# GpSimd's products u times B in the state space loop: pairs of states, one ring slot at a time

## The chip, the cores and the metric

The kernel runs on one core of one Trainium2 chip. The metric is the device time of one launch in microseconds (us); for the kernel before it is the median of three runs.

## The reference, cut to what matters

A decoder of two layers with six sublayers runs over x of 4 batches, 512 positions and 512 features. The fourth sublayer is a state space layer; 1,024 channels have 16 states each, and the heart of it is a recurrence over the 512 positions:

```python
dt = jax.nn.softplus(jnp.einsum('blr,dr->bld', dt_in, Wdt) + bdt)     # then (b, d, l)
A = -jnp.exp(A_log)                                                   # (1024, 16)
dA = jnp.exp(A[None, :, None, :] * dt[:, :, :, None])
dBu = dt[:, :, :, None] * Bm[:, None, :, :] * hs[:, :, :, None]
def step(h, inp):                      # scanned over the positions
    dA_t, dBu_t, C_t = inp
    h = dA_t * h + dBu_t
    y = jnp.einsum('bdn,bn->bd', h, C_t)
    return (h, y)
y = (y + hs * D) * silu(gate)
```

## The kernel before

The sublayers run one after another, each over all four batches; the names of this stage begin with `mb_`. All data are 32-bit floats. For each batch b the stage projects and convolves the rows into `hs` (8 tiles d of 128 channels, 512 positions), makes `dt`, spreads the rows of B and C over all partitions (`bcs`), and then goes through the loop that matters here. It has NU = 64 units: 8 tiles d (called channels below) by PU = 8 pairs j of states, unit k = 8 d + j. For each unit:

- ScalarE makes dA = exp(A dt) for both states into PSUM, two activations (L1314), into one of two places.
- GpSimd makes u = dt times hs once for each d (L1240, two places), and u times B for *two* units at once, 4 states (L1249, the quad q = units 2q and 2q + 1), into two neighbouring slots of `ring`, which has SLOTS = 6 slots of two states each.
- VectorE runs the scan along the positions (L1428). For j = 0, 2, 4 it leaves the result in the ring slot, and GpSimd multiplies it by C there (L1258, the weighting). For the other five pairs the scan goes to PSUM and VectorE multiplies by C itself and writes the slot (L1434).
- TensorE adds the weighted states up with an identity matrix in PSUM (L1397, four instructions for a unit), which sets the slot free (`summed`).

Every engine works through its list in order, and the engines meet only at semaphores. GpSimd's list is: quad q; after the third quad of a channel, u of the next channel; then the weightings of quad q - 1. TensorE's list has, between the sums, the gate products of this batch (L1348) and, in the first four channels of batches 1 to 3, the output products of the batch before (L1355), in three parts ahead of the sums of j = 2, 3 and 4. VectorE adds such an output tile to the residual after scan j = 6 (L1444), finishes a channel (L1438) after scan j = 2 of the next, and in batches 0 to 2 takes the layer norm statistics of the next batch in channel 5 after scan j = 4, and normalises its rows (L121, L124, four instructions) in channel 6 after scan j = 6. The next batch's first transposes and projections follow when the last channel is finished.

A quad waits until its two slots are free: `summed` has to reach 2q + 2 - 6 units of the batch.

Of the kernel before, what the change touches and what calls it, by code (L numbers as in the profile page):

```python
# [13 lines left out]
ALU = mybir.AluOpType  # L14
# [8 lines left out]
P = 128  # L23
B, T, H = 4, 512, 512
# [1042 lines left out]
DI, NS, RK, KC = 1024, 16, 128, 4  # L1067
DC = DI // P
# [15 lines left out]
SLOTS = 6  # L1084
POOL_UNITS = (0, 2, 4)


def mamba(nc, ps, ident, eps, x_in, x_out, dram):


    with ExitStack() as ctx:
        st = Stage(nc, ctx, "mb")
        xT = st.sb("xT", [P, HC, T])
        ring = st.sb("ring", [P, SLOTS, 2, T])
# [11 lines left out]
        bcs = st.sb("bcs", [P, 2 * NS, T])  # L1106
        bc_rows = nc.dram_tensor("bc_rows", (B, 2 * NS, T), F32, kind="Internal").ap()
        dt = st.sb("dt", [P, DC, T])
        u = st.sb("u", [P, 2, T])
# [24 lines left out]
        bcs_in = [st.sem(f"bcs_in{g}") for g in range(NS // 4)]  # L1134
        da_cleared = st.sem("da_cleared")
        db_ready = st.sem("db_ready")
        da_ready = st.sem("da_ready")
        scanned = st.sem("scanned")
        weighted_v, weighted_p = st.sem("weighted_v"), st.sem("weighted_p")
        summed = st.sem("summed")  # L1140
# [4 lines left out]
        PU = NS // 2  # L1145
        NU = DC * PU
        NP, NV = len(POOL_UNITS), PU - len(POOL_UNITS)

        def weighted_before(k, pool_side):
            return sum((j % PU in POOL_UNITS) == pool_side for j in range(k))  # L1150

        def slot(k):
            return ring[:, k % SLOTS, :, :]

        def da(k):
            return ps[:, 2 + 2 * (k % 2):4 + 2 * (k % 2), :]

        def gate(b, d, n=1):
            s = (DC * b + d) % GS
            return gates[:, s:s + n, :]  # L1160
# [74 lines left out]
        @block.gpsimd  # L1235
        def _(pool):
            def batch(b):
                def times_hs(d):
                    pool.wait_ge(dt_ready, 1 + 2 * b + 2)
                    pool.tensor_tensor(u[:, d % 2, :], dt[:, d, :], hs[:, d, :], ALU.mult).then_inc(u_ready, 1)  # L1240

                def times_b(q):
                    d, g = q // 4, q % 4
                    if d == 0:
                        pool.wait_ge(bcs_in[g], 1 + 32 * (b + 1))
                    pool.wait_ge(u_ready, 1 + DC * b + d + 1)
                    pool.wait_ge(summed, 1 + NU * b + max(2 * q + 2 - SLOTS, 0))
                    s = 2 * q % SLOTS
                    pool.tensor_tensor(ring[:, s:s + 2, :, :].rearrange("p s n t -> p (s n) t"),  # L1249
                                       u[:, d % 2, :].rearrange("p (a t) -> p a t", a=1).to_broadcast([P, 4, T]),  # L1250
                                       bcs[:, 4 * g:4 * g + 4, :], ALU.mult).then_inc(db_ready, 1)

                def times_c(q):
                    for k in (2 * q, 2 * q + 1):
                        if k % PU in POOL_UNITS:
                            n = NS + 2 * (k % PU)
                            pool.wait_ge(scanned, 1 + NU * b + k + 1)
                            pool.tensor_tensor(slot(k), slot(k), bcs[:, n:n + 2, :], ALU.mult).then_inc(weighted_p, 1)  # L1258

                pool.wait_ge(bcs_in[0], 1 + 32 * (b + 1))  # L1260
                times_hs(0)
                for q in range(NU // 2):
                    times_b(q)
                    if q % 4 == 2 and q // 4 + 1 < DC:
                        times_hs(q // 4 + 1)
                    if q:
                        times_c(q - 1)
                times_c(NU // 2 - 1)
                pool.wait_ge(gate_ready, 1 + 2 * b + 1)
                pool.wait_ge(y_read, 1 + DC * b + 4)  # L1270
                pool.tensor_tensor(gate(b, 0, 4), gate(b, 0, 4), hs[:, 0:4, :], ALU.mult).then_inc(yg_p, 1)

            for b in range(B):
                batch(b)
# [138 lines left out]
        def _(dve):  # L1413
# [4 lines left out]
            def by_vector(k):  # L1418
                return k % PU not in POOL_UNITS

            def scan(b, k):
                dve.wait_ge(da_ready, 1 + NU * b + k + 1)
                dve.wait_ge(db_ready, 1 + NU // 2 * b + k // 2 + 1)
                if by_vector(k):
                    dve.wait_ge(weighted_v, 1 + NV * DC * b + weighted_before(k, False))
                db = slot(k).rearrange("p n t -> p (n t)")
                h = ps[:, 6:8, :].rearrange("p n t -> p (n t)") if by_vector(k) else db
                dve.tensor_tensor_scan(h, da(k).rearrange("p n t -> p (n t)"), db, 0.0,  # L1428
                                       ALU.mult, ALU.add).then_inc(scanned, 1)

            def times_c(b, k):
                n = NS + 2 * (k % PU)
                dve.wait_ge(scanned, 1 + NU * b + k + 1)
                dve.tensor_tensor(slot(k), ps[:, 6:8, :], bcs[:, n:n + 2, :], ALU.mult).then_inc(weighted_v, 1)  # L1434
# [19 lines left out]
            def batch(b):  # L1454
# [22 lines left out]
                for k in range(NU):  # L1477
                    d, j = k // PU, k % PU
                    if waiting is not None and by_vector(k):
                        times_c(b, waiting)  # L1480
                        waiting = None
                    scan(b, k)
                    if waiting is not None:
                        times_c(b, waiting)
                    waiting = k if by_vector(k) else None
                    if b and j == 6 and d < TT:
                        add(b - 1, d)
                    if j == 2 and d:
                        finish(b, d - 1)
                    if b + 1 < B and (d, j) == (5, 4):  # L1490
                        statistics(b + 1)
                    if b + 1 < B and (d, j) == (6, 6):
                        normalise(b + 1)
# [1247 lines left out]
```

## Time and profile before

| | |
|---|---|
| median of 3 runs | 5206.32 us (5201.21 to 5211.01) |
| the profiled execution | 5206.59 us, span of its trace 5204.8 us |
| TensorE matmul busy | 4278.0 us, 82% |
| VectorE busy | 2908.2 us, 56% |
| ScalarE busy | 1871.0 us, 36% |
| GpSimd busy | 1567.6 us, 30% |
| mean granted TensorE clock | 0.921 of full speed |
| the state space loops of the four batches | from 1098.8 to 2246 us of the span, with the projections between them |

PE is TensorE, PEld its weight loads, DVE VectorE, ACT ScalarE, POOL GpSimd and SPq the DMA queue. A busy share is an average over six stages with different limits, so it doesn't say what sets the state space loop. In a timeline row the number in brackets is the idle time of the engine ahead of the instruction, and behind the arrow stands what ended it. A reported duration can reach past the start of the next instruction of the same engine; the distance between starts is then what an instruction takes of the engine.

### The profile page before, as it was taken

To read this page: it belongs to the slowest core of one execution; us is meant where nothing else is said; L and a number is where in the kernel's file an instruction comes from. 1 tells how busy PE (TensorE), PEld (TensorE's weight loads), DVE (VectorE), ACT (ScalarE), POOL (GpSimd) and SP (SyncE) were. 2 spreads that over 40 slices of the span, in tenths; PEclk is the share of its full clock that TensorE was granted. 3 is DMA by queue.
4 is the path that set the end of the run, shared out by engine and by line. 5 is a ranking of instruction groups with operands and counts; after the bars stand their busy time and mean duration, and the time that the engine had idled before them with its cause. 6 is when DMAs were issued, how large, how long until landed. Compare 5 with 4: busy or idle time off the path is not lost. (4 is left out here: it accounts for less than half of the span.)

```text
span 5204.8 us, 51119 instructions
## 1 busy us (share of the span) xinstructions
PE 4278.0 (82%) x13851; PEld 2177.7 (42%) x13852; DVE 2908.2 (56%) x4202; ACT 1871.0 (36%) x3150; POOL 1567.6 (30%) x1192
## 2 busy tenths in 40 slices
PE   7997634567688777869999998999994689999996
PEld 3443212222233232334544554554553455555553
DVE  7783588569597795946536536545545822222222
ACT  3442356343433443424524524534531012222221
POOL 0100000059394884920000000000000556666663
PEclk9998867789899898989999999999996799999998
DMA  2115201220201102030010010000003068888866
GB/s 98 48 57 184 103 8 41 79 86 8 98 23 48 66 15 88 14 136 9 1 49 9 1 41 17 1 33 17 1 1 146 1 166 191 205 203 201 192 134 160
DMA packets 202705, 386.99 MB, mean 74 GB/s; under 512 B 13856, under 2 KB 82080, under 8 KB 195744
## 3 DMA queue, kind: packets, MB, share of 16 engines
q1 hardware_dynamic: 159520, 284.13, 16.0%
q0 software_dynamic: 43008, 100.69, 9.8%
q8 instruction: 88, 1.44, 0.1%
q14 instruction: 89, 0.73, 0.0%
HBM read 287.25 MB, written 97.52 MB: 74 GB/s over the span
## 5 line engine op out<-in xcount | busy, mean ns | idle before, releaser
L1397 PE MATMUL ps<-mb_ring,ident 128*128 128x512 f32 x1024 | 520.0, 643 | 281.9 <-POOL mb_ring L1258 216.7
L2055 POOL TENSOR_SCALAR rt_at_row<-rt_count,rt_slot_row 128x128 f32<-128x128 f32 x128 | 83.1, 667 | 1851.9 <-DVE rt_entry L2323 1850.5
L1249 POOL TENSOR_TENSOR mb_ring<-mb_u,mb_bcs 128x2048 f32<-128x2048 f32 x128 | 578.5, 4528 | 22.9 <-PE ps L1397 21.9
L2578 PE MATMUL ps<-sp_w_gu,sp_xgT 128*128 x1536 | 529.8, 488 | 2.0 <-SPq L2449 1.4
L1314 ACT ACTIVATE ps<-mb_dt,mb_neg_a 128x511 f32<-128x511 f32 x512 | 329.6, 681 | 436.9 <-DVE ps L1428 347.4
L1397 PEld LDWEIGHTS ps<-mb_ring,ident 128*128 128x128 f32 x1024 | 198.0, 203 | 586.8 <-issue 418.2
L1651 ACT ACTIVATE ca_prob<-ps,ca_ntop,ca_q_scale 128x640 f32<-128x640 f32 (+3 forms) x256 | 267.4, 1044 | 418.1 <-DVE ca_ntop L1861 336.5
L1774 PE MATMUL ps<-ca_pT,ca_v 128*128 128x512 f32 (+3 forms) x1024 | 410.9, 525 | 0.6 <-ACT ca_pT L1662 0.5
L1428 DVE TENSOR_TENSOR_SCAN ps<-ps,mb_ring 128x1024 f32<-128x1024 f32 x160 | 367.4, 2296 | 21.9 <-POOL mb_ring L1249 3.6
L2596 PE MATMUL ps<-sp_w_d,sp_hidT 96*128 x768 | 361.2, 593 | 0.0
L2507 POOL DMA_INDIRECT out_rows<-sp_y,sp_out_idx x192 | 308.1, 1605 | 174.5 <-POOL sp_out_idx L2501 163.1
L2628 DVE TENSOR_TENSOR sp_hid<-ps,sp_act_g 128x192 f32<-128x192 f32 x192 | 68.7, 358 | 500.8 <-ACT sp_act_g L2538 500.8
L2578 PEld LDWEIGHTS ps<-sp_w_gu,sp_xgT 128*128 128x128 f32 x1536 | 278.0, 191 | 157.0 <-issue 5.2
L1857 DVE TENSOR_REDUCE ca_top<-ps 128x1 f32<-128x640 f32 (+3 forms) x256 | 261.4, 1021 | 79.3 <-PE ps L1754 79.1
L2620 DVE TENSOR_SCALAR sp_y<-ps,ex_slot_share 128x512 f32<-128x512 f32 x192 | 144.2, 751 | 258.5 <-PE ps L2596 239.7
L2529 ACT ACTIVATE sp_xgT<-ps 128x512 f32<-128x512 f32 x192 | 114.6, 597 | 472.7 <-PE ps L2567 472.6
L1749 PE MATMUL ps<-ca_kT,ca_qT 128*128 128x512 f32 x512 | 263.7, 597 | 3.9 <-ACT ca_kT L1643 3.9
L1732 PE MATMUL ps<-ca_wq,ca_xT 128*128 128x512 f32 x512 | 233.6, 601 | 13.5 <-issue 11.6
L1764 PE MATMUL ps<-ident,ca_prob 128*128 128x128 f32 x1664 | 225.8, 274 | 22.6 <-DVE ca_prob L1870 22.6
L1764 PEld LDWEIGHTS ps<-ident,ca_prob 128*128 128x128 f32 x1664 | 195.1, 141 | 113.2 <-issue 83.5
L1428 DVE TENSOR_TENSOR_SCAN mb_ring<-ps,mb_ring 128x1024 f32<-128x1024 f32 x96 | 218.7, 2278 | 41.4 <-POOL mb_ring L1249 32.6
L2496 POOL DMA_INDIRECT sp_xg<-xn_rows,sp_idx x192 | 193.6, 1009 | 155.1 <-POOL sp_idx L2492 146.1
(400 smaller groups left out, 7372.0 us busy)
## 6 DMA issues: line engine op xcount, KB each, us to landing
sp_w_gu<-in_guT SPq DMA_DIRECT2D x64, 768.0 KB, 6.6
mb_bcs<-bc_rows SPq DMA_DIRECT2D x32, 1024.0 KB, 11.7
sp_w_d<-in_downT SPq DMA_DIRECT2D x64, 384.0 KB, 8.2
mb_w_in<-in_WinT SPq DMA_DIRECT2D x64, 256.0 KB, 2.6
ctx_kv<-tm_kv SPq DMA_DIRECT2D x32, 256.0 KB, 2.1
sp_parts<-out_rows SPq DMA_DIRECT2D x8, 1024.0 KB, 7.5
tm_x_rows<-in_x SPq DMA_DIRECT2D x4, 1024.0 KB, 5.2
tm_ctxT<-in_ctxT SPq DMA_DIRECT2D x4, 1024.0 KB, 5.8
```

The lines of the kernel that those rows point to most:

```text
L1249: pool.tensor_tensor(ring[:, s:s + 2, :, :].rearrange("p s n t -> p (s n) t"), u[:, d % 2, :].rearrange("p (a t) -> p a t", a=1).to_broadc ...
L1314: last = act.activation(da(k)[:, i, 1:], dt[:, d, 1:], ACT.Exp, scale=neg_a[:, d, 2 * j + i:2 * j + i + 1])
L1397: last = pe.matmul(ps[:, d % 2, :], ident, slot(k)[:, i, :], start=(j == 0 and i == 0), stop=(j == PU - 1 and i == 1))
L1428: dve.tensor_tensor_scan(h, da(k).rearrange("p n t -> p (n t)"), db, 0.0, ALU.mult, ALU.add).then_inc(scanned, 1)
L1651: act.activation(prob[:, k % 2, 0:w], ps[:, 2 * (k % 2):2 * (k % 2) + 2, :].rearrange("p a n -> p (a n)")[:, 0:w], ACT.Exp, bias=ntop[:, k ...
L1749: pe.matmul(ps[:, 2 * (k % 2), :], q, kT[:, h // HG, 0:MEM], start=True, stop=True)
L1764: last = pe.transpose(ps[:, 4 + half, a * P:(a + 1) * P], prob[:, k % 2, m * P:(m + 1) * P], ident)
L1774: last = pe.matmul(ps[:, 6 + h % 2, s0:T], v[:, m, h // HG * DH:(h // HG + 1) * DH], pT[h % 2][:, m, s0:T], start=(m == 0), stop=(m == KT ...
L1857: own.inc(dve.tensor_reduce(top[:, k % 2:k % 2 + 1], ps[:, 2 * (k % 2):2 * (k % 2) + 2, :].rearrange("p a n -> p (a n)")[:, 0:w], AX.X, AL ...
L2507: pool.indirect_dma_start(out_rows[s % ACCS], bass.IndirectOffsetOnAxis(ap=out_idx[s][:, 0:1], axis=0), y[s][:, :], None, compute_op=ALU.a ...
L2578: last = pe.matmul(ps[:, 2 + s % 2, 0:2 * FI], xgT[:, s % 2, c, :], w_gu[:, w * HC + c, :], start=(c == 0), stop=(c == HC - 1))
L2596: last = pe.matmul(ps[:, 6 + s % 2, :], hidT[:, s % 2, a, :], w_d[:, w * 2 + a, :], start=(a == 0), stop=(a == 1))
```

## The change

GpSimd makes u times B for one unit (2 states, 1,024 elements a partition) instead of for a quad (4 states, 2,048 elements). Each such product waits for its own slot alone: `summed` has to reach k + 1 - 6 for unit k. `db_ready` counts units instead of quads, and VectorE's scan waits for its own unit. The order of GpSimd's list is now: product of unit k; after the product of j = 5, u of the next channel; then the weighting of unit k - 2. The number of products rises from 32 to 64 a batch. Nothing else is changed.

```diff
-                def times_b(q):
-                    d, g = q // 4, q % 4
+                def times_b(k):
+                    d, j = k // PU, k % PU
                     if d == 0:
-                        pool.wait_ge(bcs_in[g], 1 + 32 * (b + 1))
+                        pool.wait_ge(bcs_in[j // 2], 1 + 32 * (b + 1))
                     pool.wait_ge(u_ready, 1 + DC * b + d + 1)
-                    pool.wait_ge(summed, 1 + NU * b + max(2 * q + 2 - SLOTS, 0))
-                    s = 2 * q % SLOTS
-                    pool.tensor_tensor(ring[:, s:s + 2, :, :].rearrange("p s n t -> p (s n) t"),
-                                       u[:, d % 2, :].rearrange("p (a t) -> p a t", a=1).to_broadcast([P, 4, T]),
-                                       bcs[:, 4 * g:4 * g + 4, :], ALU.mult).then_inc(db_ready, 1)
-
-                def times_c(q):
-                    for k in (2 * q, 2 * q + 1):
-                        if k % PU in POOL_UNITS:
-                            n = NS + 2 * (k % PU)
-                            pool.wait_ge(scanned, 1 + NU * b + k + 1)
-                            pool.tensor_tensor(slot(k), slot(k), bcs[:, n:n + 2, :], ALU.mult).then_inc(weighted_p, 1)
+                    pool.wait_ge(summed, 1 + NU * b + max(k + 1 - SLOTS, 0))
+                    pool.tensor_tensor(slot(k), u[:, d % 2, :].rearrange("p (a t) -> p a t", a=1).to_broadcast([P, 2, T]),
+                                       bcs[:, 2 * j:2 * j + 2, :], ALU.mult).then_inc(db_ready, 1)
+
+                def times_c(k):
+                    if k % PU in POOL_UNITS:
+                        n = NS + 2 * (k % PU)
+                        pool.wait_ge(scanned, 1 + NU * b + k + 1)
+                        pool.tensor_tensor(slot(k), slot(k), bcs[:, n:n + 2, :], ALU.mult).then_inc(weighted_p, 1)
...
-                for q in range(NU // 2):
-                    times_b(q)
-                    if q % 4 == 2 and q // 4 + 1 < DC:
-                        times_hs(q // 4 + 1)
-                    if q:
-                        times_c(q - 1)
-                times_c(NU // 2 - 1)
+                for k in range(NU):
+                    times_b(k)
+                    if k % PU == 5 and k // PU + 1 < DC:
+                        times_hs(k // PU + 1)
+                    if k >= 2:
+                        times_c(k - 2)
+                for k in (NU - 2, NU - 1):
+                    times_c(k)
...
-                dve.wait_ge(db_ready, 1 + NU // 2 * b + k // 2 + 1)
+                dve.wait_ge(db_ready, 1 + NU * b + k + 1)
```

## Rows read from the trace of the kernel before

**Rows 1.** The page's first part: busy us, share and instructions of each engine.

```profile
PE 4278.0 (82%) x13851; PEld 2177.7 (42%) x13852; DVE 2908.2 (56%) x4202; ACT 1871.0 (36%) x3150; POOL 1567.6 (30%) x1192
```

**Rows 2.** Groups by line: out<-in, count, busy us, mean ns, idle time before.

```profile
L1249 POOL TENSOR_TENSOR mb_ring<-mb_u,mb_bcs 128x2048 f32<-128x2048 f32 x128 | 578.5, 4528 | 22.9 <-PE ps L1397 21.9
...
L1428 DVE TENSOR_TENSOR_SCAN ps<-ps,mb_ring 128x1024 f32<-128x1024 f32 x160 | 367.4, 2296 | 21.9 <-POOL mb_ring L1249 3.6 <-ACT ps L1314 2.7
...
L1258 POOL TENSOR_TENSOR mb_ring<-mb_ring,mb_bcs 128x1024 f32<-128x1024 f32 x96 | 226.0, 2355 | 21.0 <-DVE mb_ring L1428 21.0
...
L1434 DVE TENSOR_TENSOR mb_ring<-ps,mb_bcs 128x1024 f32<-128x1024 f32 x160 | 193.5, 1209 | 1.8
...
L1240 POOL TENSOR_TENSOR mb_u<-mb_dt,mb_hs 128x512 f32<-128x512 f32 x32 | 40.6, 1268 | 357.7 <-DVE mb_dt L1472 357.7
```

**Rows 3.** Timeline of GpSimd, channel 1 of batch 0.

```profile
1124.73 9.01 POOL L1249 TENSOR_TENSOR mb_ring<-mb_u,mb_bcs 128x2048 f32<-128x2048 f32 x2
1133.68 2.36 POOL L1258 TENSOR_TENSOR mb_ring<-mb_ring,mb_bcs 128x1024 f32<-128x1024 f32 x1
...
1140.47 1.26 POOL L1240 TENSOR_TENSOR mb_u<-mb_dt,mb_hs 128x512 f32<-128x512 f32 x1
1141.69 2.35 POOL L1258 TENSOR_TENSOR mb_ring<-mb_ring,mb_bcs 128x1024 f32<-128x1024 f32 x1
...
1150.76 9.02 POOL L1249 TENSOR_TENSOR mb_ring<-mb_u,mb_bcs 128x2048 f32<-128x2048 f32 x2
```

**Rows 4.** Timeline of VectorE, channel 1 of batch 1.

```profile
1436.04 2.26 DVE L1428 TENSOR_TENSOR_SCAN mb_ring<-ps,mb_ring 128x1024 f32<-128x1024 f32 x1
...
1442.21 2.29 DVE L1428 TENSOR_TENSOR_SCAN mb_ring<-ps,mb_ring 128x1024 f32<-128x1024 f32 x1 [0.36 <-ACT ps L1314]
...
1451.90 2.30 DVE L1428 TENSOR_TENSOR_SCAN ps<-ps,mb_ring 128x1024 f32<-128x1024 f32 x1
...
1455.59 2.30 DVE L1428 TENSOR_TENSOR_SCAN ps<-ps,mb_ring 128x1024 f32<-128x1024 f32 x1
1459.28 0.69 DVE L1444 TENSOR_TENSOR mb_x<-ps,mb_x 128x512 f32<-128x512 f32 x1 [1.39 <-PE ps L1355]
...
1461.23 2.30 DVE L1428 TENSOR_TENSOR_SCAN ps<-ps,mb_ring 128x1024 f32<-128x1024 f32 x1
```

**Rows 5.** Timeline of GpSimd and TensorE in the same channel.

```profile
1435.35 4.53 POOL L1249 TENSOR_TENSOR mb_ring<-mb_u,mb_bcs 128x2048 f32<-128x2048 f32 x1 [1.22 <-PE ps L1397]
...
1450.32 1.98 PE L1397 MATMUL ps<-mb_ring,ident 128*128 128x512 f32 x4 [0.95 <-POOL mb_ring L1258]
...
1462.75 4.52 POOL L1249 TENSOR_TENSOR mb_ring<-mb_u,mb_bcs 128x2048 f32<-128x2048 f32 x1 [1.22 <-PE ps L1397]
```

**Rows 6.** Timeline of batch 0: first products, first scan, and the normalisation.

```profile
1098.76 8.95 POOL L1249 TENSOR_TENSOR mb_ring<-mb_u,mb_bcs 128x2048 f32<-128x2048 f32 x2
...
1103.38 2.29 DVE L1428 TENSOR_TENSOR_SCAN mb_ring<-ps,mb_ring 128x1024 f32<-128x1024 f32 x1 [6.17 <-POOL mb_ring L1249]
...
1282.06 9.16 POOL L1249 TENSOR_TENSOR mb_ring<-mb_u,mb_bcs 128x2048 f32<-128x2048 f32 x2
...
1283.19 9.22 DVE L124 TENSOR_SCALAR mb_ln_xn<-mb_ln_xn,mb_ln_mv,mb_ln_rstd 128x512 f32<-128x512 f32 x4
...
1286.78 4.72 DVE L124 TENSOR_SCALAR mb_ln_xn<-mb_ln_xn,mb_ln_mv,mb_ln_rstd 128x512 f32<-128x512 f32 x1
```

**Rows 7.** Timeline: first products and normalisation of batch 1, then batch 3.

```profile
1403.61 8.95 POOL L1249 TENSOR_TENSOR mb_ring<-mb_u,mb_bcs 128x2048 f32<-128x2048 f32 x2
...
1593.28 9.22 DVE L124 TENSOR_SCALAR mb_ln_xn<-mb_ln_xn,mb_ln_mv,mb_ln_rstd 128x512 f32<-128x512 f32 x4
...
2024.69 8.95 POOL L1249 TENSOR_TENSOR mb_ring<-mb_u,mb_bcs 128x2048 f32<-128x2048 f32 x2
...
2240.22 2.30 DVE L1428 TENSOR_TENSOR_SCAN ps<-ps,mb_ring 128x1024 f32<-128x1024 f32 x1
```

**Rows 8.** Windows: a stretch, its length, busy us of each engine, granted clock.

```profile
1435.35:1462.75 27.40, 24.80 (x57) 10.39 (x56) 25.09 (x16) 10.80 (x17) 26.15 (x8) 1.00 0.03 10
```

## The prediction, made before the change was run

> **What bounds the kernel now.** I read the page's busy line first: TensorE leads the whole program, but the state space stage is one of six and has its own limit [rows 1]. The groups by line then give what each instruction of its loop costs [rows 2]. Per batch GpSimd has 32 quads, 24 weightings and 8 products u: 32 × 4.53 + 24 × 2.36 + 8 × 1.27 = 212 us. VectorE's list is shorter: 64 scans of 2.3 us and 40 weightings of 1.2 us are 195 us, plus what it does in between. So two engines lie near each other, and the timelines must say which one sets each channel (a channel d is 8 units, unit j of it is pair j of the states).
>
> In a channel of the first batch GpSimd never stands still, and the distances between starts give the real price: 8.95 us for two quads, so 4.47 each; 6.79 for a weighting and a quad, so 2.31 for the weighting; 1.22 for u; the channel takes 1150.76 - 1124.73 = 26.03 us [rows 3]. GpSimd sets these channels, and VectorE is a little faster. In a channel of the second batch that also adds an output tile (12 in all: four channels in each of the batches 1 to 3) the same spot of GpSimd returns only after 27.40 us, with 1.22 us spent waiting for TensorE, and VectorE waits 1.39 us for the output products before its addition [rows 4, 5]. Neither engine is full there. What turns is a loop through three engines: GpSimd's weighting of unit 2 ends at 1450.3; TensorE, which works in order, does sum 2, products, sum 3, products, sums 4 and 5; the quad that needs the slots of units 4 and 5 starts at 1462.75; behind it stand one more weighting, a quad and u before the next weighting of unit 2 [rows 5]. That is 12.5 + 14.9 = 27.4 us.
>
> **The edit's price on GpSimd.** A pair has 1,024 elements. The trace has no such instruction with this source, but the weighting is the same multiplication at the same size, 2.30 to 2.31 us from start to start [rows 3]. A line through 2,048 (4.47) and 512 (1.22) elements gives 2.30 as well. I take 2.30. The bounds: half a quad, 2.24, below; two products of 512, 2.46, above. A channel becomes 8 × 2.30 + 3 × 2.30 + 1.23 = 26.53 us, 0.50 more than now, or 4 us per batch while GpSimd sets the pace. By reported durations the same step would be 8 × 2.36 - 4 × 4.53 = +0.76, which the spacing of 26.03 (against 26.45 by durations) speaks against. The Trainium skill, Perfetto Trace Analysis, section on the GPSIMD instruction, says to time GpSimd by the spacing of consecutive starts and not by the reported window; by that rule the trace agrees, and by durations the gain below would shrink from 14 to about 9 us.
>
> **The edit's order.** The new list of GpSimd in one channel starts at (B multiplies, C weights): B0 0, B1 2.30, B2 4.60, C0 6.90, B3 9.20, B4 11.50, C2 13.80, B5 16.10, u 18.40, B6 19.63, C4 21.93, B7 24.23, next channel 26.53. VectorE's own steps, taken from a full channel with both its waits for the addition left out, put scan 2 at 6.17, scan 5 at 15.86, scan 6 at 19.55, scan 7 at 23.2 (the 25.2 of the rows less 1.39 and less 0.6 for the addition) and, one scan on, the next scan 0 at 25.4 us after scan 0 [rows 4]. A scan starts 0.15 us behind the end of its product (1103.38 against 1098.76 + 4.47) [rows 6]. Laid together: scan 0 at 2.45, scan 5 wants 18.3 and gets its data at 18.55, scan 7 gets its data at 26.7, the next scan 0 at 28.98. So GpSimd sets the channel at 26.53 us and VectorE follows it closely.
>
> Does the new order stall GpSimd? C0 at 6.90 needs scan 0, done at 4.7 (slack 2.2); C2 needs scan 2, done at 10.9 (2.9); C4 has 4.9. Behind each C stand all later B's, and behind those VectorE, so these slacks are what matters. The ring: B(k) waits for the sum six units back. TensorE's chain from C2's end at 16.1 to the end of sum 5 is the 12.5 us of today, so 28.6, and the pair that needs it is B3 of the next channel at 35.7. The loop that makes 27.40 today opens with 7 us to spare: C2 is no longer behind a quad and u. The addition could start 9.0 us behind C2's end, as now (1450.3 to 1459.28), thus at 25.1, where scan 6 ends at 24.5. VectorE is then 0.6 late, and at scan 5 of the next channel has caught up within 0.4 or so. These 12 channels go from 27.40 to 26.5.
>
> **Start and end of a batch.** The first scan of a batch needs 2.30 instead of 4.47 us of product. While GpSimd sets the pace, this 2.2 us is won again at any cut of the batch. In batches 0 to 2 VectorE then has the statistics and the normalisation of the next batch's rows. The four normalising instructions take 9.22 us. The last two end 0.9 us behind the second (1292.41 against 1291.50), so one alone is about 0.5 us; the second took 4.72 us, the length of the quad beside it, and the first waited for the quad before [rows 6]. The Trainium skill, SBUF — State Buffer, section on the two separate sides, says VectorE's two-port instructions and GpSimd lock each other out for a whole instruction; the trace agrees with the 4.72 us. From there VectorE runs full to the batch's end, so what the batch takes is fixed by when the normalisation ends, counted from the first product: now 1292.41 - 1098.76 = 193.65 us in batch 0 and 1602.50 - 1403.61 = 198.89 in batch 1; batch 2 has the same 198.9 [rows 6, 7].
>
> After: the normalisation starts 184.4 us behind the first product now. B54, which its scan needs, comes 6 × 0.50 later by the channels and 1.8 earlier in its own (21.9 against 23.7), so 1.2 later; the normalisation then starts between 184.4 and 185.6, while GpSimd is in B55 (183.4 to 185.7). The channel with B56 starts at 7 × 26.53 = 185.7, and B56, B57, B58 follow; then C56 waits for VectorE. The first normalising instruction waits for B55, the others for B56, B57 and B58, with 0.2 us lost at each (GpSimd's two quads reach over 9.16 us here, against 9.01 in the undisturbed channel [rows 3, 6]): 185.7 + 6.9 + 0.6 + 0.5 = 193.7. Batch 0 gains nothing; batches 1 and 2 gain 5.2 us each. Batch 3 has no normalisation: its last scan now starts 2240.22 - 2024.69 = 215.53 us after the first product [rows 6, 7]; after, 185.7 + 18.55 + 7.4 = 211.6, a gain of 3.9.
>
> **The sum.** 0 + 5.2 + 5.2 + 3.9 = 14.3 us less. Against the profiled execution, 5206.59 us, that is 5192.3; the median of the three runs, 5206.32, is 0.3 lower. The stages before and after are serial to this one and keep their time. Forecast: 5192 us, own range 5187 to 5198. The span of the three runs shown is 10 us; I take 0.2%, 10.4 us, as what can be told from no change.
>
> **Rivals.**
> - *The additions stay.* VectorE's wait for the output products may only move, since they stand behind sums 2 and 3 in TensorE's queue. For it: 9.0 us from C2 to the addition doesn't depend on GpSimd. Against it: C2 moves forward by 3 us in the channel. If four channels stay at 27.4, each later batch gives back 4 × 0.87 = 3.5 us: -14.3 + 10.5 = -3.8, 5202 us.
> - *The pair is dearer (slower).* One mechanism: a fixed cost on each multiplication that reads u repeated, which four states now share. The place is the 256 pairs. Break-even is 14.3 / 256 = 0.06 us over 2.30, so 2.36; at the upper bound 2.46 it is 256 × 0.16 = 41 us more, 5233 us. Against it: the line from 512 to 2,048 elements goes through the weighting, and no kind of instruction deviates.
> - *Less lead, C waits.* If VectorE is over 2.2 us late at a channel's start, C0 waits for scan 0, and B3 behind it. The loop C2, TensorE 9.0, addition, rest of the channel and scan 0 (6.4), C0, B3, B4, C2 (9.2) is 24.6 us, under 26.53, unless TensorE's chain grows by 1.9. With 20 of its instructions at half clock it would grow by about 8.6 and give 33 us in 12 channels, +79 us over the forecast. Against it: the granted clock is 1.00 in this channel [rows 8].
> - *VectorE's four normalising instructions pass together.* GpSimd's shorter instructions might let them through in one gap: the normalisation would end near 188 and not 193.7, three times, 17 us more gain, 5175 us. Against it: a waiting quad took its turn after one of them [rows 6].
>
> **Chances.** Forecast 0.6; additions stay 0.2; pair dearer 0.08, at which small excesses land near no change; C waits 0.04; normalisation passes 0.08. Faster by over 0.2% (below 5195.9): most of the forecast and the last, 0.63. Within: the rest of the forecast and the additions, 0.27. Slower: 0.10. The range 5176 to 5206 takes in the additions' case and most of the passing one.
>
> **What would show it.** Pairs at 2.30 from start to start; channels of 26.5 us in all batches, with GpSimd without idle time and no wait for TensorE; the wait before the addition under 0.8 us; the first scan 2.2 us earlier; normalisation near 8.5 us and ending 193 to 194 us after the first product in batches 0 to 2; the last scan of batch 3 at 211.6. Wrong would be a pair over 2.36, waits of C0 for scan 0 in usual channels, or channels with additions still at 27.4.

## The result: 0.2% faster, 5192.3 us

Eleven runs of the changed kernel have a median of 5192.27 us (5187.24 to 5206.97), eleven of the kernel before beside them 5205.9 us (5197.58 to 5213.03). The ratio is 0.9979, 95% interval 0.9969 to 0.9988. The single runs of both kernels scatter by 15 to 20 us, so the traces say more than single times; the profiled execution took 5191.86 us, its span 5190.1.

The page's first part, after [rows 1]:

```profile
PE 4273.7 (82%) x13837; PEld 2171.9 (42%) x13852; DVE 2904.0 (56%) x4202; ACT 1871.0 (36%) x3150; POOL 1584.8 (31%) x1320
```

Groups by line in the state space loops, after (the columns of [rows 2]):

```profile
L1248 POOL TENSOR_TENSOR mb_ring<-mb_u,mb_bcs 128x1024 f32<-128x1024 f32 x256 | 598.4, 2360 | 0.5
...
L1426 DVE TENSOR_TENSOR_SCAN ps<-ps,mb_ring 128x1024 f32<-128x1024 f32 x160 | 367.4, 2296 | 31.9 <-POOL mb_ring L1248 17.9
...
L1255 POOL TENSOR_TENSOR mb_ring<-mb_ring,mb_bcs 128x1024 f32<-128x1024 f32 x96 | 225.7, 2351 | 20.6 <-DVE mb_ring L1426 20.6
...
L1442 DVE TENSOR_TENSOR mb_x<-ps,mb_x 128x512 f32<-128x512 f32 x12 | 8.3, 691 | 7.4 <-PE ps L1353 7.4
```

The 256 pairs take 2.36 us by reported duration. GpSimd's idle time before its products fell from 22.9 us to 0.5, and the wait for TensorE that made it up is gone. VectorE's wait before the 12 additions fell from 19.0 to 7.4 us. VectorE now waits 17.9 us for pairs ahead of the scans that go to PSUM, instead of 3.6, but only 16.0 instead of 32.6 ahead of those that stay in the ring. Together that is 33.9 instead of 36.2 us: the waits have moved, and as those of the engine that follows they cost nothing.

Timelines of a channel with an addition, batch 1, after (beside [rows 3] to [rows 5]):

```profile
1427.18 9.29 POOL L1248 TENSOR_TENSOR mb_ring<-mb_u,mb_bcs 128x1024 f32<-128x1024 f32 x4
...
1436.41 2.37 POOL L1255 TENSOR_TENSOR mb_ring<-mb_ring,mb_bcs 128x1024 f32<-128x1024 f32 x1
...
1438.41 2.29 DVE L1426 TENSOR_TENSOR_SCAN mb_ring<-ps,mb_ring 128x1024 f32<-128x1024 f32 x1 [0.36 <-ACT ps L1312]
...
1443.35 2.36 POOL L1255 TENSOR_TENSOR mb_ring<-mb_ring,mb_bcs 128x1024 f32<-128x1024 f32 x1
...
1453.80 9.29 POOL L1248 TENSOR_TENSOR mb_ring<-mb_u,mb_bcs 128x1024 f32<-128x1024 f32 x4
...
1454.71 0.69 DVE L1442 TENSOR_TENSOR mb_x<-ps,mb_x 128x512 f32<-128x512 f32 x1 [0.62 <-PE ps L1353]
```

Four pairs take 1436.41 - 1427.18 = 9.23 us, 2.31 each from start to start. The first of them is still the last pair of the channel before, so the channel's own first pair starts at about 1429.5. The weighting of its unit 2 starts 13.9 us behind that (1443.35; 13.8 was forecast), ahead of the pair of unit 5 and of u, and the channel takes 26.62 us where it took 27.40. GpSimd has no bracket at all; VectorE waits 0.62 us before the addition instead of 1.39. The window over this channel, after [rows 8]:

```profile
1427.18:1453.80 26.62, 24.79 (x57) 10.39 (x56) 25.06 (x16) 10.80 (x17) 26.62 (x13) 1.00 0.03 10
```

GpSimd is busy for the whole 26.62 us, and TensorE's clock is full (granted clock 1.00).

A second limit lies close below. In batch 2 VectorE comes late to the first addition, and the next two follow faster than GpSimd's channels:

```profile
1734.06 0.69 DVE L1442 TENSOR_TENSOR mb_x<-ps,mb_x 128x512 f32<-128x512 f32 x1 [1.68 <-PE ps L1353]
...
1760.25 0.69 DVE L1442 TENSOR_TENSOR mb_x<-ps,mb_x 128x512 f32<-128x512 f32 x1 [0.18 <-PE ps L1353]
...
1786.43 0.69 DVE L1442 TENSOR_TENSOR mb_x<-ps,mb_x 128x512 f32<-128x512 f32 x1 [0.18 <-PE ps L1353]
```

They are 26.19 and 26.18 us apart. That is the loop from an addition through VectorE to sum 1 and through TensorE's list to the next addition, at full clock: 0.4 us less than GpSimd's channel.

Start of batch 0, its normalisation and the scan of unit 62, after [rows 6]. The first fence is GpSimd's timeline, the second VectorE's:

```profile
1096.94 6.94 POOL L1248 TENSOR_TENSOR mb_ring<-mb_u,mb_bcs 128x1024 f32<-128x1024 f32 x3
```

```profile
1099.41 2.29 DVE L1426 TENSOR_TENSOR_SCAN mb_ring<-ps,mb_ring 128x1024 f32<-128x1024 f32 x1 [4.02 <-POOL mb_ring L1248]
...
1283.38 8.35 DVE L124 TENSOR_SCALAR mb_ln_xn<-mb_ln_xn,mb_ln_mv,mb_ln_rstd 128x512 f32<-128x512 f32 x4
...
1314.27 2.30 DVE L1426 TENSOR_TENSOR_SCAN ps<-ps,mb_ring 128x1024 f32<-128x1024 f32 x1
```

The first scan starts 1099.41 - 1096.94 = 2.47 us behind the first product, where it was 4.62: 2.15 us earlier. One of the four normalising instructions and the pair beside it, after:

```profile
1286.44 2.52 POOL L1248 TENSOR_TENSOR mb_ring<-mb_u,mb_bcs 128x1024 f32<-128x1024 f32 x1
...
1286.69 2.56 DVE L124 TENSOR_SCALAR mb_ln_xn<-mb_ln_xn,mb_ln_mv,mb_ln_rstd 128x512 f32<-128x512 f32 x1
```

It lasts 2.56 us, the length of a pair and the moment of its own work. The four end at 1291.73, 194.79 us after the first product, a little later than before although they take 0.9 us less, because GpSimd comes to this point later. Part of that is a new wait, in channel 6 of batches 0 to 2, in GpSimd's timeline of batch 0:

```profile
1264.27 2.36 POOL L1255 TENSOR_TENSOR mb_ring<-mb_ring,mb_bcs 128x1024 f32<-128x1024 f32 x1 [0.78 <-DVE mb_ring L1426]
```

The weighting of unit 48 waits 0.78 us for its scan, since VectorE is late there behind the statistics. Towards the end of the batch something is won back. In the kernel before, the scan of unit 62 had to wait for ScalarE:

```profile
1316.04 2.30 DVE L1428 TENSOR_TENSOR_SCAN ps<-ps,mb_ring 128x1024 f32<-128x1024 f32 x1 [0.90 <-ACT ps L1314]
```

After the change it doesn't; between the end of the normalisation and the batch's last VectorE step lie 31.9 us instead of 33.0. The last scan of batch 3, after [rows 7]:

```profile
2226.15 2.30 DVE L1426 TENSOR_TENSOR_SCAN ps<-ps,mb_ring 128x1024 f32<-128x1024 f32 x1
```

It starts 2226.15 - 2013.89 = 212.26 us after the first product; before it was 215.53.

The four loops, each from its first product to the start of the step that finishes its last channel (L1438 before), in us. Here "u period" is the distance between two u products, one channel. All of it is from the timelines; the experiments stand in the same table.

| kernel | batch 0 | 1 | 2 | 3 | sum | u period, batch 0 / with additions |
|---|---|---|---|---|---|---|
| before | 226.6 | 232.1 | 232.2 | 221.2 | 912.1 | 26.03 / 27.40 |
| after | 226.7 | 226.7 | 226.7 | 217.9 | 898.0 | 26.60 / 26.62 |
| pairs_old_order | 230.1 | 229.7 | 231.0 | 221.7 | 912.4 | 26.60 / 26.62 to 27.88 |
| pairs_quad_waits | 226.7 | 226.8 | 226.8 | 219.3 | 899.6 | 26.62 / 26.63 |
| quads_u_later | 233.3 | 229.0 | 229.0 | 220.7 | 912.0 | 27.28 / 26.18, three of 26.4 |
| single_states | 231.0 | 231.1 | 236.9 | 227.0 | 925.9 | 27.73 / 27.75 |
| quads_thin_out | 226.7 | 221.9 | 221.9 | 215.7 | 886.2 | 26.03 / 26.03 |
| pairs_thin_out | 226.7 | 226.7 | 226.7 | 217.8 | 897.7 | 26.60 / 26.60 |
| quads_u_later_zeros | 228.4 | 230.6 | 229.4 | 219.7 | 908.1 | 26.45 / 26.49, two of 27.1 to 27.2 |
| quads_u_later_gates_mid | 227.0 | 228.4 | 228.3 | 220.6 | 904.3 | 26.05 to 26.5 / 26.18, three of 26.9 to 27.2 |
| pairs_norm_alone | 220.6 | 219.9 | 220.8 | 220.6 | 881.8 | 26.61 / 26.63 |
| pairs_norm_alone_c62 | 219.6 | 220.5 | 221.3 | 217.9 | 879.4 | 26.61 / 26.64 |
| quads_norm_alone | 219.5 | 224.7 | 225.2 | 221.2 | 890.6 | 26.03 / 27.40 |

The change gives 912.1 - 898.0 = 14.1 us in the loops. The two spans differ by 14.7 us; the other 0.6 lies outside. Each row is one profiled execution. Batch 3 is the same code in the changed kernel and in pairs_norm_alone and took 217.9 and 220.6 us, so a difference of up to 3 us in one batch proves nothing by itself.

### The profile page after: what moved, and what is told of

Read it like the earlier page. It is cut to its first block and busy times, and to the rows that moved or that the text cites. A ratio compares the mean times of both kernels' runs of the same rounds, so it can differ in the third digit from the quotient of the medians.

```text
span 5190.1 us, 51361 instructions
## 1 busy us (share of the span) xinstructions
PE 4273.7 (82%) x13837; PEld 2171.9 (42%) x13852; DVE 2904.0 (56%) x4202; ACT 1871.0 (36%) x3150; POOL 1584.8 (31%) x1320
## 5 line engine op out<-in xcount | busy, mean ns | idle before, releaser
L1395 PE MATMUL ps<-mb_ring,ident 128*128 128x512 f32 x1024 | 530.5, 653 | 262.8 <-POOL mb_ring L1255 190.7
L1248 POOL TENSOR_TENSOR mb_ring<-mb_u,mb_bcs 128x1024 f32<-128x1024 f32 x256 | 598.4, 2360 | 0.5
L1426 DVE TENSOR_TENSOR_SCAN ps<-ps,mb_ring 128x1024 f32<-128x1024 f32 x160 | 367.4, 2296 | 31.9 <-POOL mb_ring L1248 17.9
```

What stands on the lines that cost most here:

```text
L1248: pool.tensor_tensor(slot(k), u[:, d % 2, :].rearrange("p (a t) -> p a t", a=1).to_broadcast([P, 2, T]), bcs[:, 2 * j:2 * j + 2, :], ALU.m ...
L1395: last = pe.matmul(ps[:, d % 2, :], ident, slot(k)[:, i, :], start=(j == 0 and i == 0), stop=(j == PU - 1 and i == 1))
```

## Experiments on the order and the grain

**pairs_old_order**

```diff
-                for k in range(NU):
-                    times_b(k)
-                    if k % PU == 5 and k // PU + 1 < DC:
-                        times_hs(k // PU + 1)
-                    if k >= 2:
-                        times_c(k - 2)
+                for q in range(NU // 2):
+                    times_b(2 * q)
+                    times_b(2 * q + 1)
+                    if q % 4 == 2 and q // 4 + 1 < DC:
+                        times_hs(q // 4 + 1)
+                    if q:
+                        times_c(2 * q - 2)
+                        times_c(2 * q - 1)
```

> GpSimd's products stay pairs, each waiting for its own slot, but its list has the order of before: four pairs ahead of the weighting of unit 0, and u ahead of the weighting of unit 2. Theory 1 (the finer grain alone opens the loop through the ring): the channels are set by GpSimd at 26.6 us, VectorE runs some 3.7 us late behind an addition that comes 28.6 us into the channel, and the time is 5192 to 5194 us. Theory 2 (the gain comes from moving the weighting of unit 2 forward): the channels with additions are back at 27.4 us, the time is 5202 us or more.

Measured: 5211.63 us, ratio to the kernel before 1.0002 (0.9993 to 1.0011). With pairs alone nothing is won, but neither theory says why. GpSimd's products wait 3.5 us for TensorE over all loops, where the quads waited 21.9:

```profile
L1248 POOL TENSOR_TENSOR mb_ring<-mb_u,mb_bcs 128x1024 f32<-128x1024 f32 x256 | 595.5, 2354 | 4.1 <-PE ps L1397 3.5
```

So the finer grain alone does open the loop through the ring: seven of the twelve u periods with additions are 26.6 us, the other five 27.3 to 27.9. The time is lost in two other places. The first is the normalisation. Batch 0 has no additions, and it still takes 3.4 us more than in the changed kernel. One normalising instruction there:

```profile
1289.01 8.65 DVE L124 TENSOR_SCALAR mb_ln_xn<-mb_ln_xn,mb_ln_mv,mb_ln_rstd 128x512 f32<-128x512 f32 x1
```

It waits out four pairs of GpSimd in a row, and the four instructions take 10.02 us instead of 8.35. The normalisation ends 197.0 us after the first product instead of 194.8, and the rest of the batch takes 1.2 us more, where VectorE waits for ScalarE again. The second place is the additions. VectorE and TensorE in two channels of batch 2:

```profile
1776.27 0.69 DVE L1444 TENSOR_TENSOR mb_x<-ps,mb_x 128x512 f32<-128x512 f32 x1 [1.87 <-PE ps L1355]
...
1789.92 0.74 DVE L1438 SCALAR_TENSOR_TENSOR mb_hs<-mb_hs,mb_col,ps 128x512 f32<-128x512 f32 x1
1790.06 3.21 PE L1397 MATMUL ps<-mb_ring,ident 128*128 128x512 f32 x4 [1.88 <-DVE mb_ring L1434]
...
1793.07 2.39 PE L1355 MATMUL ps<-mb_w_out,mb_gates 128*128 128x512 f32 x4
...
1804.15 0.69 DVE L1444 TENSOR_TENSOR mb_x<-ps,mb_x 128x512 f32<-128x512 f32 x1 [1.87 <-PE ps L1355]
```

Addition to addition takes 27.88 us, five times in the three batches. From an addition to the start of the finishing step (L1438, in the next channel), where its weighting of unit 1 is done too, VectorE needs 13.65 us in this kernel (1776.27 to 1789.92). TensorE waits for that weighting and then does sum 1, output products, sum 2, products, sum 3, products before the next addition, 14.23 us here. That second loop, VectorE to TensorE and back, I had not considered for this order. In the changed kernel the same stretch is 1441.73 to 1454.71, 12.98 us. The 1.25 us between them is TensorE's clock: sum 1 takes 3.21 us instead of 1.98 and the products behind it 2.39 instead of 1.88, after a pause of 1.88 us. The granted clock is 0.60 from 1790.06 to 1793.07 and 0.77 from there to 1795.29; in the changed kernel's sum 1 it is 1.00.

**pairs_quad_waits**

```diff
-                    pool.wait_ge(summed, 1 + NU * b + max(k + 1 - SLOTS, 0))
+                    pool.wait_ge(summed, 1 + NU * b + max(2 * (k // 2) + 2 - SLOTS, 0))
```

> The changed kernel, but each pair waits until both slots of its quad are free, as before the change. Theory 1 (the per-slot wait is idle, the needed sum is there 7 us ahead): GpSimd still has no wait for TensorE, 5192 us like the changed kernel. Rival (waiting for one slot at a time is what wins): GpSimd waits again in 12 channels, 5200 to 5206 us.

Measured: 5192.49 us, ratio 0.9969 (0.9957 to 0.9981). The channels keep 26.63 us and GpSimd its full schedule. Waiting for one slot at a time is worth nothing with the new order.

**quads_u_later**

```diff
                 for q in range(NU // 2):
                     times_b(q)
-                    if q % 4 == 2 and q // 4 + 1 < DC:
-                        times_hs(q // 4 + 1)
                     if q:
                         times_c(q - 1)
+                    if q % 4 == 2 and q // 4 + 1 < DC:
+                        times_hs(q // 4 + 1)
```

> The kernel before with its quads; only u of the next channel is made after the weightings of the quad before instead of ahead of them, so the weighting of unit 2 ends 1.2 us earlier. If the loop through the weighting of unit 2, TensorE and the ring made the 27.4 us, it opens by 1.2 us: 26.1 us in the 12 channels with additions and in all others too, without the price of the pairs; normalisation in batches 1 and 2 ends 193.9 us after the first product, the time is 5190 to 5192 us. Rival (only the pairs can start early enough): 5205 us.

Measured: 5205.7 us, ratio 0.9998 (0.9988 to 1.0007). Half of the expectation came true: the channels with additions fell from 27.40 to 26.18 us, by the 1.2 us that u takes. As only the place of u in GpSimd's list was changed, this shows the loop through the ring. 26.18 us is also what the loop from addition to addition through VectorE takes, so it could not have fallen further. GpSimd's second quads of two channels in a row, the second one being the latter of the two in its row:

```profile
1439.76 4.51 POOL L1249 TENSOR_TENSOR mb_ring<-mb_u,mb_bcs 128x2048 f32<-128x2048 f32 x1 [0.23 <-PE ps L1397]
...
1461.44 9.05 POOL L1249 TENSOR_TENSOR mb_ring<-mb_u,mb_bcs 128x2048 f32<-128x2048 f32 x2
```

But every other channel rose from 26.03 to 27.28, and took it all back. TensorE, GpSimd and VectorE in a channel of batch 0:

```profile
1150.76 5.40 PE L1397 MATMUL ps<-mb_ring,ident 128*128 128x512 f32 x8 [3.29 <-POOL mb_ring L1258]
...
1156.30 4.51 POOL L1249 TENSOR_TENSOR mb_ring<-mb_u,mb_bcs 128x2048 f32<-128x2048 f32 x1 [1.13 <-PE ps L1397]
...
1163.16 2.29 DVE L1428 TENSOR_TENSOR_SCAN mb_ring<-ps,mb_ring 128x1024 f32<-128x1024 f32 x1 [2.05 <-ACT ps L1314]
```

Sums 4 and 5, eight instructions, take 5.40 us after a pause of 3.29 us, where full speed needs 3.70 (granted clock 0.50 from 1152.76 to 1154.30, the middle of the row); the quad behind them waits 1.13 us, and ScalarE, whose exponentials stand behind the gate products, lets VectorE wait 2.05 us. In the kernel before, the weighting of unit 2 stood 1.2 us later and the pause ahead of sums 4 and 5 was 1.3 us; they took 3.70 us. The long pause, 3.19 us, stood ahead of sums 2 and 3, which took 5.37 us there without a quad waiting for them.

**quads_u_later_zeros**

```diff
+                        if j == 4 and not (b and d < TT):
+                            for _ in range(3):
+                                pe.matmul(ps[0:32, d % 2, :], zero[:, :], w_out[:, 0, :], start=False, stop=False)
                         if j in POOL_UNITS:
```

> The kernel quads_u_later with work added: in each of the 20 channels without output products TensorE adds three products with a weight of zeros (0.86 us each, nothing is changed in the sum) while it waits for the weighting of unit 4. Theory (the 27.28 us of these channels come from sums 4 and 5 at half clock right behind a pause of 3.3 us, 5.40 us instead of 3.70, which the next quad and the gate products wait for): without the pause these two sums take 3.6 to 3.7 us again, the channels 26.1 us, the four loops together 912 - 16 = 896 us, the run 5190 us. Rival (it is the order of TensorE's work, not its clock): no gain, or 2 us more in each channel, 5205 us or more.

Measured: 5205.31 us, ratio 0.9999 (0.9990 to 1.0008); the profiled span was 5197.7, and the loops 908.1 us. TensorE and GpSimd in batch 0:

```profile
1147.33 3.70 PE L1403 MATMUL ps<-mb_ring,ident 128*128 128x512 f32 x8 [1.47 <-POOL mb_ring L1260]
...
1169.56 2.76 PE L1397 MATMUL ps<-mb_w_out,mb_zero 128*32 128x512 f32 x6
...
1173.75 4.59 POOL L1251 TENSOR_TENSOR mb_ring<-mb_u,mb_bcs 128x2048 f32<-128x2048 f32 x1
```

The mechanism is shown: with the added products (L1397) ahead of them the sums take 3.70 us again, at a granted clock of 1.00, GpSimd's wait for TensorE over the loops fell from 23.1 to 4.6 us, and the channels of batch 0 fell from 27.28 to 26.45 with 2.7 us of work added to each. The size missed, because GpSimd's own instructions got slower, 4.69 us a quad on average:

```profile
L1251 POOL TENSOR_TENSOR mb_ring<-mb_u,mb_bcs 128x2048 f32<-128x2048 f32 x128 | 597.0, 4690 | 5.6 <-PE ps L1403 4.6
```

**quads_u_later_shift**

```diff
         neg_a = st.sb("neg_a", [P, DC, NS])
+        zero = st.sb("zero", [P, 32])
```

> The kernel quads_u_later with an unused tile of 128 bytes a partition in the place where quads_u_later_zeros has its weight of zeros, so that the tiles behind it lie at the same places as there, and no added products. In quads_u_later_zeros GpSimd's quads took 4.69 us on average against 4.52. If the places of the tiles did that, the quads take about 4.69 us here too; if TensorE's added products did, 4.52 us.

Measured once: 5203.11 us. One execution, and its quads lie between the two expectations:

```profile
L1250 POOL TENSOR_TENSOR mb_ring<-mb_u,mb_bcs 128x2048 f32<-128x2048 f32 x128 | 585.6, 4580 | 20.0 <-PE ps L1398 19.0
```

In five traces of kernels with quads and the tiles at the old places the quads took 4.52 to 4.53 us, so 4.58 stands clear of them. Moving the tiles by 128 bytes goes with 0.06 of the 0.17 us. What the other 0.11 us are is open: no run has the added products at the old places.

**quads_u_later_gates_mid**

```diff
-                        first = 2 if d == DC - 1 else 6
+                        first = 6 if b and d < TT else 2
```

> The kernel quads_u_later with the gate products of the 20 channels without output products made ahead of sums 2 and 3 instead of 6 and 7. They then stand neither between sum 5 and ScalarE's next exponentials (whose wait of 2.05 us goes) nor in the pause's place. If the half clock still falls on sums 4 and 5, the quad behind them still waits 1.1 us and the channel stays near 27.2 us; if the gates' chain was what cost, or the clock stays up, the channels take 26.1 us and the run 5190 us.

Measured: 5198.62 us, ratio 0.9990 (0.9981 to 0.9999), loops 904.3 us. Both cases of the expectation occur in one run. Batch 0 has channels of 26.05 to 26.5 us up to its normalisation; the last channels of the later batches stay at 27.2, where sums 4 and 5 are still slow and the quad waits for them:

```profile
1565.34 7.11 PE L1397 MATMUL ps<-mb_ring,ident 128*128 128x512 f32 x12 [2.60 <-POOL mb_ring L1258]
...
1570.89 4.51 POOL L1249 TENSOR_TENSOR mb_ring<-mb_u,mb_bcs 128x2048 f32<-128x2048 f32 x1 [1.13 <-PE ps L1397]
```

Here the granted clock is 0.69 over sums 4 and 5. In batch 0 the same twelve instructions, behind a pause of the same length (2.59 us), took 5.42 us at 1.00.

## Experiments on who pays and where

**single_states**

```diff
-                    pool.tensor_tensor(slot(k), u[:, d % 2, :].rearrange("p (a t) -> p a t", a=1).to_broadcast([P, 2, T]),
-                                       bcs[:, 2 * j:2 * j + 2, :], ALU.mult).then_inc(db_ready, 1)
+                    for i in range(2):
+                        last = pool.tensor_tensor(slot(k)[:, i, :], u[:, d % 2, :], bcs[:, 2 * j + i, :], ALU.mult)
+                    last.then_inc(db_ready, 1)
```

> The changed kernel with each pair made as two products of one state: the fixed cost of a GpSimd instruction is paid twice as often. If GpSimd sets every channel, a channel takes 16 x 1.22 + 3 x 2.31 + 1.22 = 27.7 us, 1.1 more than with pairs, and the time is 5192 + about 31 = 5223 us. Rival (VectorE sets the channels, GpSimd has room): 5192 to 5200 us.

Measured: 5222.31 us, ratio 1.0037 (1.0023 to 1.0050). The channel is 27.74 us, 1.13 more for eight more instructions, 0.14 us each, and VectorE waits longer for GpSimd, 40.4 us ahead of the scans that go to PSUM against 17.9:

```profile
L1249 POOL TENSOR_TENSOR mb_ring<-mb_u,mb_bcs 128x512 f32<-128x512 f32 x512 | 636.8, 1291 | 0.5
...
L1427 DVE TENSOR_TENSOR_SCAN ps<-ps,mb_ring 128x1024 f32<-128x1024 f32 x160 | 367.4, 2297 | 52.8 <-POOL mb_ring L1249 40.4 <-ACT ps L1313 0.9
```

GpSimd sets every channel once it has no other wait.

**quads_thin_out and pairs_thin_out** (the same edit in the kernel before and in the changed one)

```diff
                 for d in dd:
-                    last = pe.matmul(ps[:, bank, :], gate(b, d)[:, 0, i * P:(i + 1) * P], w_out[:, d, :],
-                                     start=(d == 0), stop=(d == DC - 1))
+                    if b == B - 1 or d == DC - 1:
+                        last = pe.matmul(ps[:, bank, :], gate(b, d)[:, 0, i * P:(i + 1) * P], w_out[:, d, :],
+                                         start=(d == (0 if b == B - 1 else DC - 1)), stop=(d == DC - 1))
```

> The kernel before, leaving out seven of the eight matrix products of each output tile of batches 0 to 2, so that the additions come early and TensorE has room in the 12 channels that carry them. If these channels' waits are all that the change removes, they fall to 26.0 us here too: loops of 226.6 us in batches 0 to 2 and about 216 in batch 3, in total 896 us, time about 5190 us.

> The changed kernel with the same seven of eight output products of batches 0 to 2 left out. GpSimd sets every channel at 26.6 us as with them: loops of 226.7, 226.7, 226.7 and 217.9 us, in total 898 us, the time about 5192 us, that is 2 us slower than or equal to quads_thin_out: without the output products the change wins nothing. Rival (pairs are worth something in every channel): 8 us or more faster than quads_thin_out.

Seven of the eight products of each output tile of batches 0 to 2 are left out. Measured: 5179.92 us (ratio 0.9949, 0.9933 to 0.9964) with quads, 5194.08 us (0.9978, 0.9966 to 0.9989) with pairs. With the output products out of the way quads need 26.03 us for every channel and pairs 26.60: the sign of the change turns round, and pairs lose 11.5 us in the loops. The 9.5 us beyond the 2 expected are in batches 1 and 2, at the normalisation. TensorE, VectorE and GpSimd there, with quads:

```profile
1584.34 6.61 PE L1398 MATMUL ps<-mb_ring,ident 128*128 128x512 f32 x8 [3.02 <-POOL mb_ring L1258]
...
1585.37 5.04 DVE L124 TENSOR_SCALAR mb_ln_xn<-mb_ln_xn,mb_ln_mv,mb_ln_rstd 128x512 f32<-128x512 f32 x4
...
1591.10 4.51 POOL L1249 TENSOR_TENSOR mb_ring<-mb_u,mb_bcs 128x2048 f32<-128x2048 f32 x1 [2.35 <-PE ps L1398]
```

Sums 4 and 5 ran slowly (6.61 us, granted clock 0.54), the second quad had to wait for them, and while GpSimd stood still VectorE's instructions got through: 5.04 us instead of 9.22. An accident, but it points at a gain.

**pairs_norm_alone**

```diff
                 for k in range(NU):
+                    if k == NU - PU and b + 1 < B:
+                        pool.wait_ge(ln.xn_ready, 1 + b + 2)
                     times_b(k)
```

> The changed kernel; in batches 0 to 2 GpSimd starts the product of unit 56 only when VectorE has normalised the next batch's rows. Theory (three of the four normalising instructions wait out a pair each, and GpSimd is 6 us ahead at that point anyway): the normalisation takes about 2.2 us instead of 8.35 and ends 188.6 us after the first product instead of 194.8, the loops of batches 0 to 2 get 6 us shorter, GpSimd's later pairs are just in time; the run takes 5192 - 18 = 5174 us. Rival (GpSimd needs its lead afterwards, or the four instructions are slow for another reason): 5188 us or more.

Measured: 5173.28 us, ratio 0.9938 (0.9924 to 0.9952), the fastest kernel of the study. VectorE and GpSimd in batch 0:

```profile
1283.88 2.26 DVE L124 TENSOR_SCALAR mb_ln_xn<-mb_ln_xn,mb_ln_mv,mb_ln_rstd 128x512 f32<-128x512 f32 x4
...
1286.22 6.96 POOL L1248 TENSOR_TENSOR mb_ring<-mb_u,mb_bcs 128x1024 f32<-128x1024 f32 x3 [1.73 <-DVE mb_ln_xn L124]
...
1287.41 2.30 DVE L1428 TENSOR_TENSOR_SCAN ps<-ps,mb_ring 128x1024 f32<-128x1024 f32 x1
...
1289.61 2.27 DVE L1428 TENSOR_TENSOR_SCAN mb_ring<-ps,mb_ring 128x1024 f32<-128x1024 f32 x1
...
1293.12 2.30 DVE L1428 TENSOR_TENSOR_SCAN ps<-ps,mb_ring 128x1024 f32<-128x1024 f32 x1
```

The four instructions take 2.26 us (3.12 in batch 1, where more of GpSimd's last pair before the wait is still running). GpSimd gives up 1.73 us there, and its product is ready for the scan of unit 56, which starts at 1289.61 with no wait. A wait added to an engine that had a longer one ahead anyway takes 6 us out of each of three batches, 18.8 us together (680.1 - 661.3); between the medians of the two kernels lie 19 us.

**pairs_norm_alone_c62**

```diff
+        def by_pool(k):
+            return k % PU in POOL_UNITS or k == NU - 2
```

> As pairs_norm_alone, and GpSimd also does the weighting of unit 62, the last but one of each batch, so that VectorE has 1.3 us less at the end of each of the four loops. If VectorE sets the end: 5 us less than pairs_norm_alone, 5169 us; if GpSimd's last product sets it now: the same time within 2 us.

Measured: 5179.14 us, ratio 0.9952 (0.9938 to 0.9965). The intervals of this and of pairs_norm_alone overlap, and the loops are 2.4 us shorter, almost all of it in batch 3. Nothing can be told from it, and it is no 5 us.

**quads_norm_alone** (the same wait ahead of quad 28 of the kernel before)

```diff
                 for q in range(NU // 2):
+                    if 2 * q == NU - PU and b + 1 < B:
+                        pool.wait_ge(ln.xn_ready, 1 + b + 2)
                     times_b(q)
```

> The kernel before; GpSimd starts quad 28 (units 56 and 57) only when VectorE has normalised the next batch's rows. The normalisation takes 2.2 us instead of 9.22, so 7 us less, but the first scan behind it needs a whole quad, which comes 1.1 us late: 5.9 us less in three batches, 5206 - 18 = 5188 us. Channels with additions stay at 27.4 us. Rival: no gain, 5206 us.

Measured: 5189.15 us, ratio 0.9966 (0.9952 to 0.9979), as expected. Batch 0 alone is now shorter than with pairs (219.5 against 220.6), and what pairs with their order are worth is seen in batches 1 and 2: 4.8 and 4.4 us each.

## Why the prediction was right, and where it was off

- *The bound.* Two kinds of channels, GpSimd's at 26.03 and the loop through TensorE and the ring at 27.40: both thin_out runs show it. Without the output products the 27.40 is gone and with it the change's gain.
- *The price.* 2.30 us a pair was taken, 2.31 measured; a channel 26.53 was forecast, 26.60 to 26.62 measured. The working by spacing held, the one by durations (+0.76 a channel) didn't: the channel grew by 0.57. (The prediction says that by durations the gain would shrink to about 9 us. Its own figures, 0.26 us more in seven or eight channels of each batch, make it about 7.) single_states gives the fixed part again, 0.14 us for each further instruction.
- *The order.* Moving the weighting of unit 2 forward opens the loop through the ring, as forecast: quads_u_later gets its 1.2 us in these channels from that alone. It is not the only way, as pairs in the old order open this loop too; but pairs_old_order loses the time again, so the new order is what makes pairs pay. The one-slot wait has room, as the 7 us said: pairs_quad_waits. The wait before the addition was forecast at 0.6 and is 0.62 us.
- *What the working left out.* It treated the loop from the addition through VectorE to sum 1 and back to the addition as following along. The loop that it did price, through the addition, scan 0 and GpSimd, came to 24.6 us and left 1.9; this one takes 26.18 and leaves 0.4. For the new order that was enough, with TensorE's clock full in these channels, which is partly luck. For the old order with pairs it is the limit wherever the clock falls, five times 27.88 us, and with the normalisation it made my expectation for pairs_old_order wrong by 19 us.
- *The normalisation.* It was to end 193.7 us after the first product and ended at 194.8. The step that failed is "C0 at 6.90 needs scan 0 (slack 2.2)", checked in the common channel only: in channel 6 of batches 0 to 2, behind the statistics, the slack was used up and GpSimd stood 0.78 us. With seven channels of 0.07 us more the channel of unit 56 starts 1.3 us later than forecast, and 1.1 of it shows in the end. Each of three instructions waited for one pair (2.56 us), as forecast. That they take turns is not a rule, though: in pairs_old_order one instruction waited out four pairs. The batch's end made up for it: ScalarE's waits in the last channel, 0.20 and 0.90 us before, were gone, which the prediction didn't count. Batch 0 comes to +0.05 us against 0 forecast, batches 1 and 2 to -5.4 and -5.5 against -5.2.
- *Batch 3.* -3.3 against -3.9: its last scan starts at 212.3, not 211.6, from the dearer channels.
- *The sum.* -14.1 us in the loops against -14.3. Part of this closeness is luck: the later normalisation and ScalarE's vanished waits, +1.1 and -1.1 us in batch 0, cancel.
- *The rivals.* The additions stay: no, 26.62 us. The pair dearer: by 0.01 us. C0 waiting for scan 0: not in the channels with additions, but in channel 6 for 0.8 us. The normalising instructions passing together: not here, but quads_thin_out and pairs_norm_alone show it is real when GpSimd stands still. The point about TensorE's half clock, put down as a remark to one rival, was the thing to weigh more: it decides pairs_old_order in part, quads_u_later and its variants, and the accident in quads_thin_out.

## What to carry to other kernels

When two engines lie within a few per cent of each other, look in each kind of period for the loop that turns slowest, and ask of a reordering which instruction it brings forward, not how finely it waits. A change of size and order at once should be priced apart: here the finer grain cost 0.57 us in each channel that GpSimd sets, and the opened loop gave 1.4 us back in twelve; the earlier first scan, and VectorE setting the pace at the batches' ends, covered the remainder, which no run splits further. Opening one loop also needs a look at the next one, which here lay 0.4 us behind. And where two engines lock each other out, a short hold of the one that runs ahead can be the largest gain at hand: 19 us, against 14 for the whole change.

## What the runs showed of the hardware

- TensorE's clock fell to half (granted clock 0.50, 1.2 of 2.4 GHz) behind some of its pauses, and which sums stood there decided the channel: 5.40 us instead of 3.70 for eight instructions after a pause of 3.29 us in quads_u_later. Adding 2.7 us of products with zeros to the pause made it 3.70 again (granted clock 1.00) and the channel 0.8 us shorter. The length of the last pause alone doesn't decide it. In batch 0 of the changed kernel eight instructions took 3.70 us behind a pause of 2.62 us (granted clock 1.00) and, in channel 5, 5.40 us behind one of 2.61 us (0.67):

```profile
1147.91 3.70 PE L1395 MATMUL ps<-mb_ring,ident 128*128 128x512 f32 x8 [2.62 <-POOL mb_ring L1255]
...
1254.31 5.40 PE L1395 MATMUL ps<-mb_ring,ident 128*128 128x512 f32 x8 [2.61 <-POOL mb_ring L1255]
```

- VectorE's normalising instructions and GpSimd's products exclude each other for a whole instruction: 4.72 us beside a quad, 2.56 beside a pair, 2.26 for all four with GpSimd held. The Trainium skill, SBUF — State Buffer, section on the two separate sides, has this as a lock on a shared port pair, held for the whole instruction; these three numbers agree with it. Between products that GpSimd makes in a row VectorE doesn't always get its turn: it got one behind each pair in the changed kernel, and none in four pairs (8.65 us) in pairs_old_order. What decides that stays open. The scans, which take one operand from PSUM, kept their 2.3 us beside both.
- GpSimd's multiplications seem to depend a little on where the tiles lie: 4.52 us a quad, 4.58 with all later tiles moved by 128 bytes, 4.69 with TensorE's added products as well. Only the first step was isolated, in one execution.
